# Value products of two steps issued together in the narrow attentions, with a third buffer of turned weights and results in two banks

**Profile.** The page is one execution under the profiler, slowest core; times in us unless marked ns, Lnnn a source line. Parts: engine busy times, 40 slices in busy tenths (PEclk is TensorE's granted clock), DMA queues, the critical chain, the costliest instruction groups (busy, mean ns, idle before and its releaser), DMA issues.

```text
span 1291.9 us, 18414 instructions
## 1 busy us (share of the span) xinstructions
PE 1115.4 (86%) x5988; PEld 821.0 (64%) x5996; DVE 841.1 (65%) x2363; ACT 612.4 (47%) x1998; POOL 349.3 (27%) x388
## 2 busy tenths in 40 slices
PE   7689996899999997777788998996769878779998
PEld 2467864678788885444477987874534444557775
DVE  5789728874266757699677617637775556586655
ACT  6466443674222112655355616512357657655442
POOL 0311103111321002545213302221066555462000
PEclk9899998999999998898689999997989888999999
DMA  8011100010100004000040000020000000000000
GB/s 296 21 39 48 36 1 15 3 26 2 41 1 1 1 1 163 1 1 1 1 186 16 1 1 2 1 95 1 0 1 1 2 1 2 1 1 1 1 18 16
DMA packets 14013, 33.68 MB, mean 26 GB/s; under 512 B 4064, under 2 KB 7776, under 8 KB 12896
## 3 DMA queue, kind: packets, MB, share of 16 engines
q1 hardware_dynamic: 13920, 32.52, 7.1%
HBM read 31.47 MB, written 1.05 MB: 25 GB/s over the span
## 4 chain that ended last, share of the span: by engine, by line
PE 57%; DVE 28%; ACT 9%; issue 4%; DMA 1%; POOL 0%; SPq 0%; DVEq 0%; another core or an unknown queue 0%; ACTq 0%; POOLq 0%
PE bank L491 8%; PE bank L659 7%; PE bank L755 5%; PE bank L882 4%; PE bank L693 4%; PE bank L723 4%; ACT S L1218 3%; DVE newton L1420 3%; PE bank L902 2%; ACT S L1045 2%; PE bank L506 2%; DVE S L1413 2%; DVE H L1413 2%; PE bank L569 2%; DVE neg_max L1608 2%
## 5 line engine op out<-in xcount | busy, mean ns | idle before, releaser
L1218 ACT ACTIVATE S<-bank,n_max 128x128 f32<-128x128 f32 (+1 forms) x384 | 134.0, 368 | 57.4 <-DVE n_max L1936 55.2
L1288 POOL TENSOR_TENSOR S<-S,row_sum 128x512 f32<-128x512 f32 x64 | 66.5, 1040 | 299.9 <-DVE row_sum L1597 168.2
L1349 POOL TENSOR_TENSOR S<-S,n_sum 128x512 f32<-128x512 f32 (+2 forms) x104 | 102.7, 987 | 137.8 <-DVE n_sum L1946 137.5
L882 PE MATMUL bank<-H 128*128 128x512 f32 (+1 forms) x192 | 112.0, 670 | 24.4 <-ACT S L1218 23.2
L491 PE MATMUL bank<-A,H 128*128 128x256 f32 x512 | 114.0, 380 | 0.0
L1936 DVE TENSOR_REDUCE n_max<-bank 128x4 f32<-128x512 f32 (+1 forms) x96 | 64.1, 668 | 67.8 <-PE bank L882 66.3
L491 PEld LDWEIGHTS bank<-A,H 128*128 128x128 f32 x512 | 96.0, 190 | 14.1 <-issue 1.4
L902 PEld LDWEIGHTS bank<-consts,S 128*128 128x128 f32 (+1 forms) x400 | 53.6, 152 | 65.6 <-issue 53.8
L1045 ACT ACTIVATE S<-bank,neg_max,q_rstd 128x128 f32<-128x128 f32 x128 | 56.9, 453 | 77.4 <-DVE neg_max L1420 77.4
L902 PE MATMUL bank<-consts,S 128*128 128x128 f32 (+1 forms) x400 | 68.8, 298 | 20.2 <-DVE R L1979 18.0
L506 PE MATMUL bank<-xT,A 128*128 128x512 f32 x128 | 65.9, 639 | 21.4 <-ACT S L1028 19.5
(11 more groups left out here) (280 smaller groups left out, 2794.2 us busy)
## 6 DMA issues: line engine op xcount, KB each, us to landing
Bw<-in_L_wo SPq DMA_DIRECT2D x2, 2048.0 KB, 12.2
Bw<-in_moe_w SPq DMA_DIRECT2D x1, 3072.0 KB, 13.7
A<-in_moe_w SPq DMA_DIRECT2D x1, 2992.0 KB, 10.2
A<-in_L_wq SPq DMA_DIRECT2D x1, 2048.0 KB, 12.1
Bw<-in_L_wqT SPq DMA_DIRECT2D x1, 2048.0 KB, 7.7
x_sb<-in_x SPq DMA_DIRECT2D x2, 512.0 KB, 8.8
A<-in_L_wk SPq DMA_DIRECT2D x1, 1024.0 KB, 7.7
Bw<-in_L_wvT SPq DMA_DIRECT2D x1, 1024.0 KB, 6.4
```

What stands on the lines that cost most here:

```text
L882: mm = nc.tensor.matmul(dst[:, 0:w], nqx[s][t % 2][:, f, g, :], kbd[f][t % 2][:, 0:w], start=True, stop=True)
L1218: e = nc.scalar.activation(np_ring[gi % 6][:, cols], bank[3 + gi % 2][:, cols], ACT.Exp, bias=n_max[:, gi % 6, u:u + 1], accum_out=n_sum[: ...
L1349: nc.gpsimd.tensor_tensor(v, v, broadcast(n_sum[:, gi % 6, 0:m], [P, m, w]), ALU.mult)\
```

**Timings so far.**

| | before |
|---|---|
| median of 3 runs | 1294.38 us (1292.44 to 1295.46) |
| the profiled execution | 1293.99 us, span 1291.9 us |
| PE busy | 1115.4 us (86%) |
| DVE busy | 841.1 us (65%) |
| ACT busy | 612.4 us (47%) |
| POOL busy | 349.3 us (27%) |
| mean granted TensorE clock | 0.943 |
| chain that ended last, by engine | PE 57%, DVE 28%, ACT 9%, issue 4% |

**Task.**

```python
# narrow attention of the second pair (stages 4 and 5): 16 heads of 16, 112 keys, and a small one with 16 keys
q = _ln((x @ Wq + bq).reshape(b, s1, H, HD), qn_w, qn_b)
ctx = _attn(qT, k, v)                  # softmax(q k / sqrt(16)) v
ctx_dca = _attn(qT, k_dca, v_dca)      # the same queries on 16 more keys
return (ctx + ctx_dca) @ Wo + bo
...
# narrow attention of the fourth pair (stages 12 and 13): 32 heads of 8, 128 keys
q = apply_axial_rope(q, pos_map); k = apply_axial_rope(k, ctx_pos_map)
w = softmax(einsum('bqhd,bkhd->bhqk', q, k) * 8 ** -0.5)
return einsum('bhqk,bkhd->bqhd', w, v).reshape(b, n, 256) @ Wout + bout
...
# every layer: x = x + tanh(gate) * layer(layernorm(x), ctx)
```

**Change tried.** TensorE issues value products in even steps only, those of steps i-6 and i-5 together; odd steps have none. The turned weights get a third buffer, and the copy into it waits for the value product three steps back. The result of a batch goes to bank 0 for even and to bank 7 for odd batches, so that a pair can span two batches; the projection then has bank 6 alone and waits for the residual of the pair of batches before. OUT_LAG is 6 where it was 5, which also moves by one step ScalarE's copy of the result, the projection and VectorE's residual, statistics, centring and quantisation.

```diff
-TURN_LAG, OUT_LAG = 4, 5
+TURN_LAG, OUT_LAG, TURNED = 4, 6, 3
...
-        np_ring, npt_ring = ring(S, 2048, 6), ring(R, 3072, 2)
+        np_ring, npt_ring = ring(S, 2048, 6), ring(R, 3072, TURNED)
...
                     for f in range(2):
                         if f == 0 and t % 2 == 0:
-                            pe.wait_ge(resid_done, 2 * n + max(t // 2 - 1, 0))
-                        mm = nc.tensor.matmul(bank[6 + t // 2 % 2][:, (t % 2) * D:(t % 2 + 1) * D],
+                            pe.wait_ge(resid_done, 2 * n + t // 2)
+                        mm = nc.tensor.matmul(bank[6][:, (t % 2) * D:(t % 2 + 1) * D],
...
-                    j = i - OUT_LAG
-                    if 0 <= j < len(steps):
+                    for j in (i - OUT_LAG, i - OUT_LAG + 1) if i % 2 == 0 else ():
+                        if not 0 <= j < len(steps):
+                            continue
                         t, f, g, k, gi = steps[j]
                         bt = na.batch_base + t
-                        dst = bank[0]
+                        dst = bank[7 * (t % 2)]
                         who, count = na.turned_copy(gi)
                         pe.wait_ge(n_ptc_a if who == "scalar" else n_ptc_v, count)
-                        if k == 0:
-                            if bt:
-                                pe.wait_ge(n_otc, bt)
+                        if k == 0 and bt >= 2:
+                            pe.wait_ge(n_otc, bt - 1)
...
-                        if gi >= 2:
-                            act.wait_ge(n_otm, gi - 1)
+                        if gi >= TURNED:
+                            act.wait_ge(n_otm, gi - TURNED + 1)
...
-                        nc.scalar.activation(n_out, bank[0][:, 0:256], ACT.Copy).then_inc(n_otc, 1)
+                        nc.scalar.activation(n_out, bank[7 * (t % 2)][:, 0:256], ACT.Copy).then_inc(n_otc, 1)
...
-                y = bank[Y_BANKS[n][j] if n in SPLIT else 6 + j][:, :].rearrange("p (b d) -> p b d", b=2)
+                y = bank[Y_BANKS[n][j] if n in SPLIT else 6 if s in (2, 6) else 6 + j][:, :].rearrange("p (b d) -> p b d", b=2)
...
-                        if gi >= 2:
-                            dve.wait_ge(n_otm, gi - 1)
+                        if gi >= TURNED:
+                            dve.wait_ge(n_otm, gi - TURNED + 1)
```

More of the change, by code:

```diff
@@ L918, in narrow @@
                                                       vdca[:, t, ff * P:(ff + 1) * P],
-                                                      npt_ring[gi % 2][:, ff * P:(ff + 1) * P],
+                                                      npt_ring[gi % TURNED][:, ff * P:(ff + 1) * P],
                                                       start=False, stop=True, skip_group_check=True)
@@ L927, in narrow @@
                                                       vpad[f][t % 2][0:na.keys, at:at + 32],
-                                                      npt_ring[gi % 2][0:na.keys, u * P:(u + 1) * P],
+                                                      npt_ring[gi % TURNED][0:na.keys, u * P:(u + 1) * P],
                                                       start=(k == 0), stop=(g == na.groups - 1),
@@ L1202, in narrow @@
                         act.wait_ge(n_ptm, gi + 1)
-                        if gi >= 2:
-                            act.wait_ge(n_otm, gi - 1)
+                        if gi >= TURNED:
+                            act.wait_ge(n_otm, gi - TURNED + 1)
                         w, m = (P, 256) if f == "dca" else (na.keys, 512)
-                        nc.scalar.activation(npt_ring[gi % 2][0:w, 0:m], bank[5][0:w, 0:m], ACT.Copy)\
+                        nc.scalar.activation(npt_ring[gi % TURNED][0:w, 0:m], bank[5][0:w, 0:m], ACT.Copy)\
                             .then_inc(n_ptc_a, 1)
@@ L1975, in narrow @@
                         dve.wait_ge(n_ptm, gi + 1)
-                        if gi >= 2:
-                            dve.wait_ge(n_otm, gi - 1)
+                        if gi >= TURNED:
+                            dve.wait_ge(n_otm, gi - TURNED + 1)
                         w, m = (P, 256) if f == "dca" else (na.keys, 512)
-                        nc.vector.tensor_copy(npt_ring[gi % 2][0:w, 0:m], bank[5][0:w, 0:m]).then_inc(n_ptc_v, 1)
+                        nc.vector.tensor_copy(npt_ring[gi % TURNED][0:w, 0:m], bank[5][0:w, 0:m]).then_inc(n_ptc_v, 1)
                     if i < len(steps):
```

**Outcome.** The edit hardly moved the run time (+0.39%).

| | before | after |
|---|---|---|
| median of 20 runs each | 1292.5 us (1288.08 to 1298.78) | 1297.01 us (1294.56 to 1302.53) |
| ratio after to before | | 1.0039, 95% interval 1.0023 to 1.0054 |
| the profiled execution | 1293.99 us, span 1291.9 us | 1296.85 us, span 1294.7 us |
| PE busy | 1115.4 us (86%) | 1104.8 us (85%) |
| DVE busy | 841.1 us (65%) | 838.9 us (65%) |

The change makes the kernel 0.39% slower: a small loss, but the interval of the ratio leaves out 1. The predicted time was 1297.5 us, in a range of 1287 to 1306. TensorE is busy for 10.6 us less, and none of that reaches the end.

The account below looks back on a forecast made before the run. TensorE was taken to set the second attention's undisturbed step (1.85 us), while VectorE was busier in the first (82.39 of 100 us). Terms -3 + 4 - 3.5 + 6 gave about +3.5 us: 1297.5 us, range 1287 to 1306.

Parts of the forecast that it names:

- The prediction's 6 us for the first attention: First narrow attention, VectorE's work one step later: 1.5 us lost for each of 4 pairs of batches, 6 us.
- Uneven steps: First attention, period five: quantisation joins a step with query work, two neighbouring steps leave VectorE unfilled; part of 6 us lost.
- the predicted loss of 1.5 us for each of four pairs of batches: First narrow attention: estimated loss from VectorE's work moved one step within a five-step period, 6 us in all.
- The later projection: Output projection waiting for the copied result, now after an odd step: 0.5 us added to each of 8 waits, 4 us lost.
- The shift in the second attention: Second attention: centring no longer ahead of the turned copy, some 1.2 us back, three times, 3.5 us gained.
- The pairs: Second attention: pairing value products saves one group start per pair, estimated 0.1 us, so 3 us over 32 pairs.
- The strongest way to the other side: VectorE's burst spreads, 5.17 us wait and slow score products vanish: some 3 us more three times, 1288 us; faster-by-over-0.2% chance 0.34.
- The extra bank and buffer: Third turned-weights buffer and second result bank in the narrow attentions: claimed to remove no wait that lasts; no size given.

**Why the prediction was right, and which of its terms were off.**

The prediction was slower by 3.1 us on the known 1294.38 us (its terms add up to 3.5); measured were 1297.01 us beside 1292.5 us, 4.5 us more. That the time itself came within 0.5 us is in part luck: the kernel before measured 1.9 us less than the value it was reckoned from, and the loss was 1.4 us more.

**The main cause.** The change puts VectorE's residual, statistics, centring and quantisation one step later, and in the first narrow attention, whose period is five steps, this costs more than all gains. With this shift alone, in the kernel before, the time rose by 0.35% (4.5 us, 95% interval of the ratio 1.0023 to 1.0048). With the shift of statistics, centring and quantisation taken back in the full change, the time fell from 1.0039 to 0.9981 of before, by 7.5 us. The prediction's 6 us for the first attention stand beside 6.9 us in the traces of before and after, 3.7 us in the trace with the shift alone and 8.7 us between the traces of the change with and without it. The granted clock in that attention was 0.82 before and 0.88 with the shift alone, so the shift cost its 3.7 us in spite of the better clock; it was 0.83 with the change and 0.87 with the shift taken back, so a part of the 8.7 us may be the clock.

**Uneven steps.** This is the mechanism that the prediction named: two neighbouring steps with little for VectorE but maxima, then a quantisation and the query work of the next batch in one step. The traces show it: VectorE's idleness for scores rises from 7.0 to 19.3 us between 520 and 640 us with the change, to 19.1 with the shift alone, and is 7.4 with the shift taken back. The prediction charged the burst to VectorE only. It goes on through ScalarE: the delayed maximum holds the exponentials, and the copy of a batch's result stands behind them, so TensorE's projection waits up to 5.91 us and nothing behind it in TensorE's order can start. The Trainium skill, "TensorE: Matmul & The Clock Gate", in the table at its head, says that ScalarE and VectorE take their instructions strictly first in, first out. The trace agrees: in this batch the last exponential starts at 586.94 us and the copy at 587.27 us, though the value products whose result it copies had started by 576.80 us and took less than 1 us; the projection follows at 587.72 us.

**A second way, which the prediction left out.** It put nothing on who else waits for the later quantisation. TensorE turns the quantised rows of the first four batches for the next stage at a fixed step near the end of the attention. Before, the rows were ready; with the change TensorE stands idle there for 5.18 us, and for 4.9 to 5.3 us in all five kernels that have the shift in this attention, against 0, 0.3 and 0.9 us in the three that do not. Before that wait TensorE was 1.1 us behind the kernel before, after it 6.2 of the final 6.9 us. So the predicted loss of 1.5 us for each of four pairs of batches has the right sum, but most of it did not come evenly. Nor is the wait all cost: with the shift alone TensorE was 3.2 us behind when it began, 8.4 us when it ended and 3.7 us at the end of the attention. No kernel was run with that turn alone moved by a step, so how the loss divides between uneven steps and this wait is open.

**The copy of the result.** With the copy put ahead of the exponentials, and VectorE's places left as in the change, the kernel took 0.9978 of before, 7.9 us less than with the change, and the first attention 144.3 us instead of 149.1. So the shift and the position of the copy act together and their prices do not add; the share of either in the 6.9 us is not settled.

**The later projection.** Predicted: 0.5 us more at each of 8 waits, 4 us. Measured: in the second attention the wait went from 0.74 to 1.40 us and their sum from 5.7 to 10.3 us, 4.6 us more idleness. Without the pairs the wait was 0.95 us (7.1 us in sum), so 1.4 us of this come from the lag and 3.2 us from the pairs, whose odd step before the projection has no value product to fill the time, as the prediction had it. With the copy ahead of the exponentials the waits were gone but for one of 0.5 us and that stretch took 6.4 us less than with the change: of 9.8 us of idleness removed about two thirds came through. By that share the 4.6 us would have cost some 3 us, an estimate.

**The shift in the second attention.** Predicted: 3.5 us back, because the centring no longer stands ahead of a turned copy. With the old places in the second attention the kernel took 4.0 us more than with the change (3.6 us by the traces), and the wait for the copy was 4.82 us instead of 3.21. The same shift by one step is a gain in a period of eight steps and a loss in one of five.

**The pairs.** Predicted: 3 us, as 0.1 us for each start of a group saved. Without the pairs the second attention took 185.1 us instead of 182.6, 2.5 us more, though its projections waited 3.2 us less. The size is near, the mechanism right only in part: an undisturbed pair of steps takes 3.65 us instead of 3.70, 0.05 us less. At half clock the pair of value products takes 1.08 us where two single ones take 0.66 us each, so part of the rest may lie behind the waits; that was not measured by itself. Without the pairs the whole kernel took 4.8 us more than with them, and 3.4 us of the difference in the traces lie in the last stage, which the change does not touch; this was not foreseen.

**The strongest way to the other side** was that VectorE's burst would come so far apart that the 5.17 us wait and the slow score products after it vanish. The wait shrank to 3.21 us, and the next score product still took 1.91 us instead of 1.12.

**The extra bank and buffer** were said to remove no lasting wait. No kernel was run with them alone. With the change in the second attention only, bank and buffer included, the kernel took 0.9986 of before, 1.8 us less. The 2.5 us of the pairs already hold the longer waits that the pairs bring; with the 3.6 us of the shift, less the 1.4 us of waits from the lag, they make 4.7 us. The traces give 2.8 us. With stages good to about 2 us, this neither shows nor excludes that bank and buffer, the later copy or the single bank of the projection cost something.

**What to carry to other kernels.**

When engines run one loop with fixed lags, a changed lag moves every piece of side work to other steps. List that work by its step modulo the period before and after, for each period that the loop has: two heavy pieces in one step and two empty neighbouring steps can cost time even when no engine's total grows. List too what waits for that work at a fixed step elsewhere and did not move with it: here TensorE's turn of the quantised rows, which had no wait before and 5.2 us after. Then follow whatever the delayed result releases through each engine's order; a short copy on which another engine waits should stand ahead of work that depends on the heavy piece.

**What the runs showed of the hardware that was not expected.**

The same code of the last stage took 169.3 to 173.1 us in the eight traces, and what differs there is TensorE's granted clock. Without the pairs the granted clock was 0.57 in the 12 us before the first expert product and 0.83 from 20 to 40 us after it, and the last stage took 172.9 us. With the pairs it was 0.97 and 1.00, and the same stage took 169.5 us. With the copy ahead of the exponentials the clock in the 12 us before was 0.50, the last projection took 2.08 us instead of 1.13, and the last stage took 173.1 us; so that kernel gave 3.6 us of its gain away again. The levels are the 1.2 and 2.4 GHz of the clock.

It is tempting to read this as one stage handing its clock to the next, but the traces do not show that. In the first 20 us after the first expert product the kernel without pairs had the higher clock of the two (0.91 against 0.85), and its loss fell in two places behind that, some 1.6 us between 23 and 34 us after that product and as much again between 88 and 108 us. With VectorE's shift alone the clock in the 12 us before was 0.94 and nothing was lost in the first 86 us, and still 1.6 us were lost between 86 and 106 us after it, in a stretch where the clock was 0.83 (from 80 to 100 us) against 0.91 with the change.

Nor does it belong to a kernel. Of the 20 runs of the change six had a mean granted clock of 0.937 and took 1299.9 to 1302.5 us, and fourteen had 0.943 to 0.946 and took 1294.6 to 1298.2 us: one program in two groups whose medians lie 4.6 us apart, as much as the change itself costs. The end of the second attention is sparse, with and without the pairs: it has waits of 0.3 to 1.2 us between short groups of products. The Trainium skill, "TensorE: Matmul & The Clock Gate", in the part on the clock gate, says that the clock is gated by how busy TensorE has been. The traces agree so far as the falls follow sparse work, but much the same sparse work kept the full clock in one kernel and not in the others, and no run here says what decided it. A difference of a few us between two such kernels therefore needs many runs of both, and a stage time from one trace needs its granted clock beside it.
